# Softmax probabilities reach their transposed form by SBUF-to-SBUF DMAs and VectorE's 32x32 transposes, not by TensorE

**Profile.** How to read it: one execution, slowest core, us unless ns; L and a number is a source line. 1 busy time by engine, 2 the same in 40 slices (tenths; PEclk the granted TensorE clock), 3 DMA queues, 4 the chain that set the end, 5 groups by cost and what they waited for, 6 DMA issues and landing times.

```text
span 917.7 us, 11850 instructions
## 1 busy us (share of the span) xinstructions
PE 886.6 (97%) x4150; PEld 732.2 (80%) x4150; DVE 479.5 (52%) x985; ACT 247.2 (27%) x543; POOL 17.3 (2%) x28
## 2 busy tenths in 40 slices
PE   2879999999999999999999999999999999999997
PEld 2778888888877777777888888888888888888886
DVE  6685333335577777777653744244454444344442
ACT  0685322234232222222122122222112222221112
POOL 0110000000000000000000000000000000000000
PEclk9999999999999999999999999999999999999999
DMA  9931002100345555553100211121220112111200
GB/s 357 421 139 13 1 0 73 64 0 0 74 113 137 132 131 128 134 137 93 46 1 30 80 59 66 44 69 69 69 70 24 69 69 69 46 69 69 70 24 23
DMA packets 33826, 75.19 MB, mean 82 GB/s; under 512 B 8064, under 2 KB 11136, under 8 KB 29696
## 3 DMA queue, kind: packets, MB, share of 16 engines
q1 hardware_dynamic: 33792, 74.74, 25.9%
HBM read 66.33 MB, written 8.40 MB: 81 GB/s over the span
## 4 chain that ended last, share of the span: by engine, by line
PE 93%; DMA 3%; SPq 2%; DVE 1%; ACT 1%; issue 0%; DVEq 0%; ACTq 0%
PE bank L245 29%; PE bank L247 29%; PE bank L246 29%; PE bank L501 3%; DMA S<-in_adj 3%; SPq L255 2%; PE bank L432 1%; PE bank L350 1%; PE bank L361 1%; ACT S L597 0%; SPq L257 0%; DVE WvT L1023 0%; PE bank L369 0%; PE bank L370 0%; DVE G_lo L858 0%
## 5 line engine op out<-in xcount | busy, mean ns | idle before, releaser
L245 PE MATMUL bank<-G_hi,ring_hi 128*128 128x512 f32 x256 | 100.7, 393 | 4.8 <-DVE G_lo L858 4.8
L245 PE MATMUL bank<-U,ring_hi 128*128 128x512 f32 x256 | 103.9, 406 | 0.1
L245 PE MATMUL bank<-V,ring_hi 128*128 128x512 f32 x256 | 102.8, 402 | 0.0
L247 PE MATMUL bank<-U,ring_lo 128*128 128x512 f32 x256 | 102.5, 400 | 0.0
L246 PE MATMUL bank<-U,ring_hi 128*128 128x512 f32 x256 | 102.0, 398 | 0.0
L245 PE MATMUL bank<-HT,q_T 128*128 128x512 f32 x256 | 101.0, 395 | 0.0
L246 PE MATMUL bank<-G_lo,ring_hi 128*128 128x512 f32 x256 | 100.6, 393 | 0.0
L247 PE MATMUL bank<-G_hi,ring_lo 128*128 128x512 f32 x256 | 100.5, 393 | 0.0
L247 PE MATMUL bank<-V,ring_lo 128*128 128x512 f32 x256 | 100.1, 391 | 0.0
L247 PE MATMUL bank<-HT,q_T 128*128 128x512 f32 x256 | 99.9, 390 | 0.0
L246 PE MATMUL bank<-V,ring_hi 128*128 128x512 f32 x256 | 99.8, 390 | 0.0
(11 more groups left out here) (128 smaller groups left out, 1391.8 us busy)
## 6 DMA issues: line engine op xcount, KB each, us to landing
S<-in_adj SPq DMA_DIRECT2D x16, 1024.0 KB, 20.6
A_blk<-in_adj SPq DMA_DIRECT2D x64, 256.0 KB, 5.1
adj_row<-in_adj SPq DMA_DIRECT2D x15, 1024.0 KB, 4.8
H<-in_x SPq DMA_DIRECT2D x4, 1024.0 KB, 13.8
x_in<-in_x SPq DMA_DIRECT2D x16, 256.0 KB, 2.6
x_scratch<-x_out SPq DMA_DIRECT2D x16, 256.0 KB, 2.1
x_in<-x_scratch SPq DMA_DIRECT2D x16, 256.0 KB, 2.7
x<-x_out SPq DMA_DIRECT2D x16, 256.0 KB, 2.0
```

Source lines behind the costliest of these rows:

```text
L245: nc.tensor.matmul(pe_out, hi_l, hi_r, start=first, stop=False)
L247: return nc.tensor.matmul(pe_out, lo_l, hi_r, start=False, stop=last)
```

**Old kernel.**

| what | value |
|---|---|
| time, median of 3 runs | 918.75 us (917.99 to 919.72) |
| the profiled execution | 919.51 us, span 917.7 us |
| TensorE busy | 886.6 us (97%), granted clock 0.996 |
| VectorE, ScalarE busy | 479.5 us (52%), 247.2 us (27%) |
| chain that ended last | PE 93%, DMA 3% |
| a group of q: 48 matmuls, first start to next group's start | 484.99 to 495.87 us |
| first and last exponential, of tiles 1 and 15 | 531.2 and 894.9 us |
| TensorE's waits after 500 us that the trace names | 1.1 us in total |

**Task.**

```python
def _L0_gnn_ref(x, Coefficient2, A):           # N x N: D^-1/2 (A' + I) D^-1/2, A' = (A + A^T)/2
    adj = adjacent_mat((A + A.T) * 0.5)
    return (Coefficient2 @ adj) @ x

def _L1_gnn_ref(sent_embed, adj_tensor, W_q, b_q, W_k, b_k, W_v, b_v):
    q = sent_embed @ W_q.T + b_q
    k = sent_embed @ W_k.T + b_k
    v = sent_embed @ W_v.T + b_v
    z = (q @ k.T) / sqrt(512)
    spare_z = z * adj_tensor
    spare_z = where(spare_z == 0.0, -10000.0, spare_z)
    attn = softmax(spare_z, axis=1)
    return relu(attn @ v)

h = maximum(_layernorm(x), 0.0)
x = x + _L0_gnn_ref(h, adj, adj)
h = maximum(_layernorm(x), 0.0)
x = x + _L1_gnn_ref(h, adj, W_q, b_q, W_k, b_k, W_v, b_v)
```

**Change tried.** TensorE no longer transposes the probabilities. When a row tile's exponentials are done, SyncE issues four DMAs that move quarter b of the columns of `prob` (128 rows by 512) to partitions 32b to 32b+31 of `P_blk`, in 2 KB pieces; then VectorE transposes 32x32 blocks from `P_blk` to `P_T`, one instruction for each quarter of the product. It reads elements 16 apart (64 bytes) and writes elements 4 apart (16 bytes). ScalarE and VectorE split `P_T` into high and low parts. A block of 128 probabilities then belongs to every 16th key, so V tile t is taken from every 16th column of `HT`, which needs all of `HT` first: the first group of q goes ahead of V. All four score banks of tile t+1 now stand ahead of the product of tile t. On VectorE the four transposes of tile t stand ahead of the four scores of tile t+1, and the low parts of quarters 2 and 3 behind them. The adjacency rows are loaded into the `prob` buffer itself, after the four DMAs of the tile that held it have landed.

```diff
--- before.py
+++ after.py
@@ -83,8 +83,10 @@
     x_out = at("x_out", [P, 2, D], f32, REG_G + 52 * KB)
     normed = at("normed", [P, 2, D], f32, REG_G + 56 * KB)
 
-    adj_row = at("adj_row", [P, N], f32, REG_G + 32 * KB)
-    prob = [at("prob0", [P, N], f32, REG_G + 40 * KB), at("prob1", [P, N], f32, REG_G + 56 * KB)]
+
+
+    P_blk = at("P_blk", [P, 4, D], f32, REG_G + 32 * KB)
+    prob = [at("prob0", [P, N], f32, REG_G + 56 * KB), at("prob1", [P, N], f32, REG_G + 40 * KB)]
     q_T = at("q_T", [P, 2, DT, D], f32r, REG_G)
 
     ring_hi = [at(f"ring_hi{b}", [P, QT, P], f32r, REG_R + 2 * KB * b) for b in range(2)]
@@ -98,6 +100,8 @@
     ident = at("ident", [P, P], f32, REG_R + 8 * KB)
     wrow = at("wrow", [P, D], f32, REG_R + 8 * KB + 512)
     bv_row = at("bv_row", [P, D], f32, REG_R + 10 * KB + 512)
+
+    P_T = [at(f"P_T{b}", [P, QT, P], f32, REG_R + 8 * KB + 512 + 2 * KB * b) for b in range(2)]
     junk = at("junk", [P, D], f32, REG_R + 12 * KB + 512)
     small = REG_R + 14 * KB + 512
     cols = {}
@@ -305,8 +310,8 @@
             for j in range(2):
                 sp.wait_ge(x1_stored[j], 16 * NT // 2)
 
-            def adj_load(i):
-                sp.dma_start(adj_row[:, :], adj[ds(i * P, P), :]).then_inc(adj_in, 16)
+            def adj_load(i, j):
+                sp.dma_start(prob[j][:, :], adj[ds(i * P, P), :]).then_inc(adj_in[j], 16)
 
             def x1_load(i, j):
                 sp.dma_start(x_in[:, j, :], x1_dram[ds(i * P, P), :]).then_inc(x1_in[j], 16)
@@ -315,21 +320,43 @@
                 sp.wait_ge(out_ready, i + 1)
                 sp.dma_start(out[ds(i * P, P), :], x_out[:, j, :]).then_inc(out_stored[j], 16)
 
+            def blocks(t, j):
+                sp.wait_ge(prob_ready, t + 1)
+                for b in range(4):
+                    sp.dma_start(P_blk[32 * b:32 * b + 32, :, :], prob[j][:, b * D:(b + 1) * D]).then_inc(blk_in[j], 16)
+
+            def after_blocks(t, j):
+                sp.wait_ge(blk_in[j], 64 * (t // 2 + 1) if isinstance(t, int) else 32 * (t - j) + 64)
+                adj_load(t + 2, j)
+
+            def rows_out(t, j):
+                out_store(t, j)
+                if not isinstance(t, int) or t < NT - 2:
+                    x1_load(t + 2, j)
+
             x1_load(0, 0)
             x1_load(1, 1)
+
+            sp.wait_ge(h_T, NT)
+            sp.wait_ge(cbias_ready, 1)
+            adj_load(0, 0)
             sp.wait_ge(v_done, NT)
-            adj_load(0)
-
-            sp.dma_start(prob[1][:, :], adj[P:2 * P, :]).then_inc(adj1_in, 16)
-            with sp.Fori(0, NT // 2 - 1) as i:
+            adj_load(1, 1)
+            blocks(0, 0)
+            after_blocks(0, 0)
+            blocks(1, 1)
+            after_blocks(1, 1)
+            rows_out(0, 0)
+            with sp.Fori(1, NT // 2 - 1) as i:
                 for j in range(2):
                     t = 2 * i + j
-                    sp.wait_ge(s_ready, NQ * t + 2 * NQ)
-                    adj_load(t + 2)
-                    out_store(t, j)
-                    x1_load(t + 2, j)
+                    blocks(t, j)
+                    after_blocks(t, j)
+                    rows_out(t - 1, 1 - j)
             for t in range(NT - 2, NT):
-                out_store(t, t % 2)
+                blocks(t, t % 2)
+                rows_out(t - 1, 1 - t % 2)
+            rows_out(NT - 1, 1)
             for j in range(2):
                 sp.wait_ge(out_stored[j], 16 * NT // 2)
 
@@ -465,14 +492,14 @@
 
 
             def v_tile(t):
-                pe.wait_ge(hT_lo, t + 1)
+                pe.wait_ge(hT_lo, NT)
                 if t < 2:
                     pe.wait_ge(x1_ready, NT - 1 + t)
                 else:
                     pe.wait_ge(vsum_ready, t - 1)
                 for a in range(DT):
-                    rows = slice(t * P, (t + 1) * P)
-                    last = three(Y[t % 2][:, :], HT[:, a, rows], HT[:, DT + a, rows],
+                    hi, lo = (HT[:, a + half, :].rearrange("p (k c) -> p c k", c=NT)[:, t, :] for half in (0, DT))
+                    last = three(Y[t % 2][:, :], hi, lo,
                                  WvT[:, 0, a, :], WvT[:, 1, a, :], a == 0, a == DT - 1)
                 last.then_inc(v_done, 1)
 
@@ -482,6 +509,8 @@
                 for a in range(DT):
                     if a >= 2:
                         pe.wait_ge(qt_lo, DT * g + a - 1)
+                    if a == 2 and isinstance(g, int) and g == 0:
+                        transpose_h(NT - 1, 1)
                     for d in range(DT):
                         cols_g = ds(g * D, D)
                         last = three(TB[a % 2][:, :], M_w[:, 0, d, a * P:(a + 1) * P], M_w[:, 1, d, a * P:(a + 1) * P],
@@ -495,12 +524,6 @@
                     last = three(Z[n][:, :], q_T[:, 0, d, r * P:(r + 1) * P], q_T[:, 1, d, r * P:(r + 1) * P],
                                  HT[:, d, n * D:(n + 1) * D], HT[:, DT + d, n * D:(n + 1) * D], d == 0, d == DT - 1)
                 last.then_inc(z_done, 1)
-
-            def transpose_p(j, q):
-                for k in range(QT):
-                    last = nc.tensor.transpose(TB[q % 2][:, k * P:(k + 1) * P],
-                                               prob[j][:, (QT * q + k) * P:(QT * q + k + 1) * P], ident[:, :])
-                last.then_inc(blocks_T, 1)
 
             def pv(t, j, q):
                 for k in range(QT):
@@ -516,35 +539,20 @@
                 if not final:
                     if r == QT - 1:
                         pe.wait_ge(qt_lo, DT * g + 2 * DT)
-                    for n in range(NQ - 1):
+                    for n in range(NQ):
                         z_bank(t + 1, (r + 1) % QT, n)
-                pe.wait_ge(prob_ready, t + 1)
-                if not (first_group and r == 0):
-                    pe.wait_ge(lo_ready, NQ * t + RING3)
-                transpose_p(j, 0)
-                transpose_p(j, 1)
-                if not final:
-                    z_bank(t + 1, (r + 1) % QT, NQ - 1)
-                q_next = r == QT - 2 and not last_group
-                if q_next:
-                    pe.wait_ge(lo_ready, NQ * t + RING3 + 2)
+                if r == QT - 2 and not last_group:
                     q_group(g + 1)
                 if not (first_group and r < 2):
                     pe.wait_ge(relu_ready, t - 1)
                 for q in range(NQ):
 
                     pe.wait_ge(lo_ready, NQ * t + RING3 + q + 1)
-                    if q < NQ - 2:
-                        if q_next:
-                            pe.wait_ge(qt_lo, DT * g + 2 * DT - 1 + q)
-                        transpose_p(j, q + 2)
                     pv(t, j, q)
 
+            pe.wait_ge(hT_lo, QT)
+            q_group(0)
             for t in range(NT):
-                if t == 2:
-                    transpose_h(NT - 1, 1)
-                if t == NT - 2:
-                    q_group(0)
                 v_tile(t)
             pe.wait_ge(qt_lo, DT)
             for n in range(NQ):
@@ -580,6 +588,11 @@
                 act.wait_ge(at_ready, NQ * m + q + 1)
                 act.wait_ge(ring_used, NQ * m + RING2 + q - 1)
                 nc.scalar.activation(ring_hi[q % 2][:, :, :], A_T[q % 2][:, :, :], ACT.Copy).then_inc(hi_ready, 1)
+
+            def p_hi(t, q):
+                act.wait_ge(pt_ready, NQ * t + q + 1)
+                act.wait_ge(ring_used, NQ * t + RING3 + q - 1)
+                nc.scalar.activation(ring_hi[q % 2][:, :, :], P_T[q % 2][:, :, :], ACT.Copy).then_inc(hi_ready, 1)
 
             def t_hi(m, ring0, q):
 
@@ -692,15 +705,14 @@
 
             def q_hi(g):
                 for a in range(DT):
+                    if a == 2 and isinstance(g, int) and g == 0:
+                        h_hi(NT - 1, 1)
                     act.wait_ge(qt_done, DT * g + a + 1)
                     nc.scalar.activation(q_T[:, 0, a, :], TB[a % 2][:, :], ACT.Identity,
                                          bias=qbias[:, a:a + 1]).then_inc(qt_hi, 1)
 
+            q_hi(0)
             for t in range(NT):
-                if t == 2:
-                    h_hi(NT - 1, 1)
-                if t == NT - 2:
-                    q_hi(0)
                 act.wait_ge(vsum_ready, t + 1)
                 nc.scalar.activation(V[:, 0, t, :], x_out[:, t % 2, :], ACT.Copy).then_inc(v_hi_ready, 1)
 
@@ -721,18 +733,19 @@
             def phase3(g, r, first_group, last_group):
                 t, j = QT * g + r, r % 2
                 final = last_group and r == QT - 1
-                if not (first_group and r == 0) and not final:
+                q_next = r == QT - 2 and not last_group
+                if not (first_group and r == 0):
                     relu(t - 1, 1 - j)
-                t_hi(t, RING3, 0)
-                t_hi(t, RING3, 1)
-                if final:
-                    relu(t - 1, 1 - j)
-                if r == QT - 2 and not last_group:
-                    q_hi(g + 1)
-                t_hi(t, RING3, 2)
-                t_hi(t, RING3, 3)
```

(71 more changed lines are left out.)

**After the run.** Slower: a run takes 6.3% more time than it did.

The changed kernel took 976.96 us, median of 4 runs (976.0 to 978.38), against 918.98 us: 1.0635 times as long (95% interval 1.0623 to 1.0648). The profiled spans are 974.2 and 917.7 us, 56.5 us apart.

What follows compares the result with a forecast made beforehand. TensorE was taken to bound the attention, the loop nearly even with it. 28 to 31 us saved, 10 back at the ends and some 3 for a longer loop made about 16 us less: 903 us, range 893 to 927.

Steps and rivals of the forecast that it cites:

- the DMA term of the loop: Attention loop: four DMAs take about 5.3 us until the last lands, by the 256 KB loads of adjacency blocks.
- the loop: Exponential, DMAs, VectorE work, scores and handovers make about 21.9 us, nearly even with TensorE's 21.8 us a tile.
- The transposes: Loop on VectorE: four transposes, two low parts, reciprocal and finish take about 5.5 us, at 0.71 us each.
- The exponential, the scores and the handovers: Loop: exponential 2.2 us with its accumulator, four scores at 2.07 us each, row maximum and handovers 0.6 us.
- A q group: Attention: each q group gives 10.9 us back, helping absorb a loop a few tenths longer.
- What TensorE saves: Attention: 256 transposes leave TensorE, about 0.11 us each, 28 us in all; a tile falls from about 23.7 to 21.8 us.
- The ends: Tile 0 loses about 8 us to late low parts, tile 15 about 2 us to poorly hidden DMAs and first block.
- Moving q ahead of V, and strided V: Ahead of attention: the move costs nothing; V's strided weight loads have 188 of 227 ns to hide in and could show.
- The strided transposes: VectorE: 64-byte reads double transposes to 1.4 us, loop 24.7 us, time about 927 us; strongest way to slower (slower: 0.20).
- The scores in the loop: VectorE: four scores at 2.07 us count in the loop because they now stand behind the transposes.

**Why the prediction was wrong.**

**The main cause.** The prediction was 903 us; the kernel took 976.96 us, against 918.98 before. The four DMAs that carry a tile's probabilities to the block buffer each write 32 partitions from a source in SBUF, and took 10.0 to 10.4 us from first issue to use. They stand in a loop (exponential, DMAs, VectorE's transposes, the next tile's scores, next exponential), which so became 26.3 us long and more, over the 21.8 us of a tile's matmuls on TensorE and over the 23.6 us of a tile before. With only the destination changed, each partition copied to itself (the values then stand in wrong places) and everything else kept, the DMAs took 4.5 us and the kernel 905.16 us. That is 71.8 us less, more than the 58 us that the change lost.

**The step that failed: the DMA term of the loop.** The prediction named the loop, put it at 21.9 us and called it nearly even with TensorE. Its DMA term was 5.3 us and measured 10.0. It was read from the loads of adjacency blocks, whose median landing is 5.1 us. Those have the same 32-partition destinations, but come from HBM in 512-byte pieces, and the number is the landing of one of four loads, without the issues ahead of it. The issue of four in the kernel before, from its timeline:

```profile
297.05 1.85 SPq L281 DMA_DIRECT2D A_blk<-in_adj  x4
```

Two errors lie in it. First, a move here takes 0.6 us to issue, so the last of four is issued about 2 us after the first: with the moves taken from HBM instead, a move landed after 4.8 us, no later than assumed, but the buffer was ready only after 7.7 us. Second, the same moves from SBUF landed after 6.5 us, which made it 10.0 us.

**The transposes: too small, and hidden by luck.** Transposes, two low parts, reciprocal and finish were put at 5.5 us, with 0.71 us for a transpose. They measured 6.0, which looks close, but a transpose took 1.10 us. With contiguous transposes of 0.71 us the same stretch took 4.95 us, so the term was half a microsecond too large for its own assumption, and that hid half of the 1.1 us that the strides cost. The exponential, the scores and the handovers held within 0.4 us each.

A loop that is nearly even has no room: 4.7 us of error in one term came back in every tile. From the exponential of tile 1 to that of tile 15 it was 400.8 us with these moves, 342.9 us with the straight ones and 363.8 us before. A q group was to give its 10.9 us back; the tiles with one stood 36.3 us apart where 21.8 and 10.9 make 32.7, since VectorE, still busy with the late scores, delivered the low parts of q late too: 21.9 us of TensorE's time in three waits.

**What TensorE saves: right.** About 28 us were expected for 256 transposes, 0.11 us each, which makes 24.6 us for the fourteen tiles from tile 1's exponential to tile 15's. With the straight destination, those fourteen tiles took 20.9 us less than before, in spite of what was left of late low parts. The gain was in the change; the loop took it and more. The 905.16 us of that run lie close to the 903 us forecast, with a DMA term of 4.5 us where 5.3 had been assumed.

**The ends: right in kind, too small.** 10 us were expected: 8 in tile 0, where the low parts of quarters 2 and 3 (the last two, counted from 0) wait for the scores of tile 1, and 2 in tile 15. The loss was 10.6 us up to tile 1 (1.1 of it already there at tile 0) and 8.9 us after tile 15's exponential, since the same 10 us moves stand open there. With the straight destination they were 5.8 us (536.97 against 531.15) and 1.9 us (24.75 against 22.8), and TensorE's wait in the product of tile 0 was 5.9 us.

**Moving q ahead of V, and strided V: nearly right.** It was said that the move costs nothing and that weight loads of 188 ns might show. With this part alone in the kernel before, it took 921.14 us, 2.7 us more. V's loads went from 188 to 302 ns and its matmuls from 0.227 to 0.237 us apart (45.5 us for 192).

**The strided transposes: the named danger, and only the second cost.** The way to a slower kernel was to be transposes of 1.4 us and a time of 927 us. They took 1.10 us; with contiguous ones (0.71 us, keys paired wrongly) the kernel took 962.34 us, 14.6 us less, and still 43.6 us more than before. With the straight destination they stayed at 1.10 us and the kernel was faster than before: given short moves, the strides fit into TensorE's period. The Trainium skill, SBUF — State Buffer, Door 1, says that successive accesses which each touch a new 16-byte line pay a penalty; the trace agrees, 711 to 1104 ns for the transposes and 188 to 302 ns for the loads.

**The scores in the loop: right, and it matters.** The prediction counted four scores in the loop because they stand behind the transposes in VectorE's program. TensorE's 48 score matmuls last 10.9 us and could cover the DMAs, but in this order the next exponential waits for both. With two of four scores put ahead and DMAs as slow as they were, VectorE's waits for the moves fell from 119.3 us to 16.0 and the kernel to 961.1 us. It fell no further, since TensorE then waited 2.1 us in the middle of a tile's product for the low part of the third quarter, which still stood behind the other two scores.

**What stays open.** The straight copy changes the number of partitions that a DMA writes and also that source and destination partition are the same. The runs don't part these two. The Trainium skill, SBUF — State Buffer, Door 1, gives a reason for the first: partitions 0 to 31 lie on 8 of the 16 DMA ports, and it states 189 to 218 GB/s for them. The window with moves from HBM into 32 partitions, 212 GB/s, agrees; 131 GB/s from SBUF into the same partitions is lower than that rule gives, and what brings it down further was not tried.

**What to carry to other kernels.**

Where work that one engine hands round (exponential, DMA, transpose, score) comes back to where it started, add up the whole round and compare it with the bound engine's period; if the two are nearly even, every term needs a row of its own kind. A DMA's term is the issues ahead of it plus its landing, and the row for it must match in source and in destination partitions (the piece size differed here too; what it does was not tested). And see which work stands behind a wait in program order: it is in the loop though its data is not.

**What the runs showed of the hardware.**

- The same megabyte in the same 2 KB pieces, between the same two buffers in SBUF, took 4.5 us partition to partition and 10.0 to 10.4 us when each of the four DMAs wrote 32 partitions. Even 32 KB moves that wrote 4 partitions each took 6.1 us for four, longer than eight times the bytes straight.
- The Trainium skill, DMA: Bandwidth & Descriptors, Where 436 GB/s comes from, says that the fabric side binds copies within SBUF, at 435 GB/s. The windows of such copies here don't come near it: 309 GB/s straight, 131 GB/s in the changed kernel.
- TensorE's clock fell after waits. In the changed kernel its matmuls started 0.43 us apart after a wait of 3.16 us, not 0.227, until 663.7 us; the second row is the window of it, with the granted clock third from the end, 0.51 of full speed, the level of 1.2 GHz:

```profile
658.00 0.79 PE L250 MATMUL bank<-V,ring_hi 128*128 128x512 f32 x1 [3.16 <-DVE ring_lo L806]
658.60 0.63 PE L251 MATMUL bank<-V,ring_hi 128*128 128x512 f32 x1
659.02 0.63 PE L252 MATMUL bank<-V,ring_lo 128*128 128x512 f32 x1
```

```profile
657.00:661.00 4.00, 3.00 (x7) 2.42 (x8) 1.61 (x5) 2.61 (x3) 0.00 (x0) 0.51 0.07 28
```

  The 13 matmuls from 658.00 to 663.72 took 5.7 us where 13 of 0.227 make 3.0, so such a stretch costs TensorE about 2.8 us (an estimate from these rows). In ordinary tiles that should have cost little, since the loop and not TensorE set the pace there; how much of the 58 us it made up in the tiles with a q group and at the ends no run parts. After the waits of 2.06 us with two scores ahead the granted clock of 640 to 700 us was 1.00.
